# DLRM tower with a CIN: the rotated rows' load moved to the next step, and a pair's replication cut into three transfers

## What was changed

The three transfers that fill x0rot for chunk n are issued by ScalarE's queue at item 3 of the step whose layer 0 uses them (step n - 1) instead of at item 23 of the step before. A pair of x0rep is filled by three transfers instead of two: the pair's first block of rows goes to partitions 32 to 95 (before 0 to 63), its second to 0 to 31 and to 96 to 127 (before 64 to 127). The weights are laid out to match, and the semaphore counts 48 for a pair instead of 32.

```diff
--- before.py
+++ after.py
@@ -43,6 +43,7 @@
 CHUNK = LANES * P
 CHUNKS = BT * Q
 ROT = 3
+PARTS = ((32, 96, 0), (0, 32, 1), (96, 128, 1))
 ROWS0 = ROT * F
 ROTATIONS = list(range((F + 1) // 2))
 T0 = -(-len(ROTATIONS) // ROT)
@@ -57,7 +58,7 @@
 SPREAD_PLACE = 6
 TRANSPOSE_PLACE = 13
 STACK_PLACE = 18
-ROT_PLACE = 23
+ROT_PLACE = 3
 DIRECT1_PLACE = 2
 RELU2_PLACE = 1
 MAPS1_PLACE = 5
@@ -360,10 +361,10 @@
 
                         sp.wait_ge(s_prod, upto(c, at(c, 2, j)))
                         sp.nop(nofuse=True)
-                    for i in range(2):
+                    for lower, upper, i in PARTS:
                         rows = x0rows[parity, 4 * j + 2 * i:4 * j + 2 * i + 1, :]
-                        rows = bass.AP(rows.tensor, rows.offset, [[0, HALF], [1, 2 * CHUNK]])
-                        sp.dma_start(pair(parity, j)[HALF * i:HALF * (i + 1), :, :].rearrange("p b n -> p (b n)"),
+                        rows = bass.AP(rows.tensor, rows.offset, [[0, upper - lower], [1, 2 * CHUNK]])
+                        sp.dma_start(pair(parity, j)[lower:upper, :, :].rearrange("p b n -> p (b n)"),
                                      rows).then_inc(s_rep[j], 16)
 
             def spill(t):
@@ -572,7 +573,7 @@
                         chunk, parity = c - 1, (q + 1) % 2
                 if j == 0:
                     dve.wait_ge(made, 2 * (c + 1))
-                dve.wait_ge(s_rep[j], 32 * (chunk + 1))
+                dve.wait_ge(s_rep[j], 48 * (chunk + 1))
                 nc.vector.tensor_tensor(out, pair(parity, j), twice(maps), ALU.mult) \
                     .then_inc(s_prod, 1)
 
@@ -694,8 +695,8 @@
                     if k == place(items, STACK_PLACE) and ahead:
                         stack_copy(c + 2)
                         store_rows(act, c + 2, q % 2)
-                    if k == place(items, ROT_PLACE) and ahead:
-                        rotations(act, c + 2, q % 2)
+                    if k == ROT_PLACE and more and not first:
+                        rotations(act, c + 1, (q + 1) % 2)
                     if k == head + DIRECT1_PLACE:
                         relu_direct(ps_z1, 1, 0, q % 2, s_direct1)
                     if k == head + RELU2_PLACE and not first:
@@ -936,8 +937,9 @@
 
         full = np.zeros((2 * T1, HALF, S), f32)
         full[:F] = w
-        by_half = full.reshape(I1, 2, 2, HALF, S).transpose(0, 2, 1, 3, 4)
-        return np.ascontiguousarray(by_half.reshape(T1, P, S).transpose(1, 0, 2))
+        by_half = full.reshape(I1, 2, 2, HALF, S).transpose(0, 2, 1, 3, 4).reshape(T1, 2, HALF, S)
+        parts = [by_half[:, i, np.arange(lower, upper) % HALF] for lower, upper, i in sorted(PARTS)]
+        return np.ascontiguousarray(np.concatenate(parts, axis=1).transpose(1, 0, 2))
 
 
     swap = np.r_[HALF:S, 0:HALF]
```

## The computation

```python
e = stack([tbl_f[ids[:, f]] for f in range(39)], axis=1)      # B=2048, F0=39, D=16
x0 = xk = e
for idx, (W, b) in enumerate(params):                         # W: (39, fk, 128); fk = 39, 64, 64
    z = relu(einsum('bhd,bkd,hks->bsd', x0, xk, W) + b[None, :, None])
    if idx != 2:
        xk = z[:, :64, :]; direct.append(z[:, 64:, :])
    else:
        direct.append(z)
z = sum(concatenate(direct, axis=1), axis=-1)                  # (B, 256)
h = relu(concatenate([z, dense_ctx], axis=1) @ W_top1 + b_top1)
y = relu(h @ W_top2 + b_top2) @ W_top3
```

## The kernel as it stood

| | |
|---|---|
| time, median of 3 runs | 3149.96 us (3137.16 to 3150.29) |
| profiled execution | 3165.39 us, span 3163.3 us |
| granted TensorE clock, mean | 0.908 |
| busy: TensorE / VectorE / ScalarE / GpSimd | 2570.1 / 2187.2 / 1407.8 / 2131.0 us |
| moved by DMA | 466.03 MB, mean 147 GB/s |
| q1 (x0rep) / q10 (x0rot, stores) | 47.2% / 17.6% of 16 DMA engines' span |
| chain that ended last: DMA into x0rep / VectorE | 41% / 25% of the span |

### Its profile

One profiled execution on the slowest core, in us unless ns is written; L12 is line 12 of the kernel. 1 busy time (PEld: TensorE's weight loads), 2 busy tenths in 40 slices (PEclk: granted clock), 3 DMA queues, 4 the chain that ended last, 5 costly groups with the idle time before them and its releaser, 6 DMA issues.

```text
span 3163.3 us, 34929 instructions
## 1 busy us (share of the span) xinstructions
PE 2570.1 (81%) x8424; PEld 1622.1 (51%) x8424; DVE 2187.2 (69%) x1943; ACT 1407.8 (45%) x1571; POOL 2131.0 (67%) x1332
## 2 busy tenths in 40 slices
PE   0687887798788788788788878779778788878889
PEld 0454554455555455455555555455455555555555
DVE  0577677677677677668668667767767767766872
ACT  1353444444344354444445344444434445444444
POOL 6576676676776776677677667667667677665560
PEclk9898899898898898899899889889889889889899
DMA  3776776676676676676677677677667667667650
GB/s 87 168 161 139 154 169 141 144 174 144 142 171 145 140 170 147 143 165 153 140 162 158 139 155 164 140 149 168 143 142 172 141 149 171 144 144 165 159 129 0
DMA packets 154033, 466.03 MB, mean 147 GB/s; under 512 B 44920, under 2 KB 59384, under 8 KB 146301
## 3 DMA queue, kind: packets, MB, share of 16 engines
q1 hardware_dynamic: 119334, 348.33, 47.2%
q10 hardware_dynamic: 14632, 111.63, 17.6%
q0 software_dynamic: 19968, 5.15, 1.8%
HBM read 455.13 MB, written 9.84 MB: 147 GB/s over the span
## 4 chain that ended last, share of the span: by engine, by line
DMA 41%; DVE 25%; issue 12%; PE 8%; SPq 8%; DVEq 1%; ACT 0%; POOL 0%; ACTq 0%; POOLq 0%
DMA x0rep<-x0rows 41%; DVE prod L576 8%; SPq L366 7%; DVE lo L319 7%; DVE prod L556 6%; DVE ps_v L576 4%; PE ps_z L779 3%; PE ps_z L791 2%; PE ps_z L818 2%; DVEq L575 0%; DVEq L290 0%; PE maps L889 0%; PE ps_v L889 0%; PE ps_z L907 0%; PE ps_z L870 0%
## 5 line engine op out<-in xcount | busy, mean ns | idle before, releaser
L319 POOL TENSOR_TENSOR lo<-prod,hi 128x1024 fp32r<-128x1024 f32 x576 | 1375.0, 2389 | 824.6 <-ACT hi L676 777.7
L576 DVE TENSOR_TENSOR prod<-x0rep,maps 128x1024 f32<-128x1024 f32 x896 | 1066.5, 1214 | 754.0 <-DMA x0rep<-x0rows 740.3
L791 PE MATMUL ps_z<-lo,w_hi 128*128 128x512 f32 x1920 | 787.9, 499 | 451.2 <-DVE lo L319 415.7
L676 ACT ACTIVATE hi<-prod 128x1024 fp32r<-128x1024 f32 x576 | 609.4, 1058 | 1157.8 <-DVE prod L576 1141.9
L779 PE MATMUL ps_z<-prod,w_sb 128*128 128x512 f32 (+1 forms) x2176 | 1106.4, 642 | 14.9 <-DVE prod L556 14.9
L818 PE MATMUL ps_z<-hi,w_lo 128*128 128x512 f32 x1920 | 827.1, 431 | 64.9 <-ACT hi L676 63.2
L818 PE MATMUL ps_z<-hi,w_hi 128*128 128x512 f32 x1920 | 764.0, 398 | 0.0
L791 PEld LDWEIGHTS ps_z<-lo,w_hi 128*128 128x128 f32 x1920 | 376.0, 202 | 730.3 <-DVE lo L319 449.9
L447 POOL DMA_INDIRECT emb<-tbl,ids_sb x624 | 598.6, 959 | 125.8 <-issue 89.5
L779 PEld LDWEIGHTS ps_z<-prod,w_sb 128*128 128x128 f32 (+1 forms) x2176 | 449.7, 207 | 407.8 <-issue 350.0
L676 ACT ACTIVATE hi<-ps_v 128x1024 fp32r<-128x1024 f32 x384 | 393.1, 1024 | 337.0 <-DVE ps_v L576 322.5
(11 more groups left out here) (54 smaller groups left out, 399.6 us busy)
## 6 DMA issues: line engine op xcount, KB each, us to landing
x0rep<-x0rows SPq DMA_DIRECT2D x1280, 256.0 KB, 5.6
x0rot<-x0rows ACTq DMA_DIRECT2D x186, 546.0 KB
emb<-tbl,ids_sb POOLq DMA_INDIRECT x624, 7.0
x0rows<-x0stack ACTq DMA_DIRECT2D x62, 78.0 KB
x0rows<-x0stack ACTq DMA_DIRECT2D x62, 42.0 KB
x0rep<-w_split SPq DMA_DIRECT2D x1, 1920.0 KB, 8.0
logits<-logit SPq DMA_DIRECT2D x15, 128.0 KB, 20.3
x0rep<-logits SPq DMA_DIRECT2D x1, 1920.0 KB, 7.8
```

What stands on the lines that cost most here:

```text
L319: op(lo[:, split_slot(q, c, k, LOS), :, :], product_of(q, c, k), hi[:, split_slot(q, c, k, HIS), :, :].bitcast(F32), ALU.subtract).then_in ...
L576: nc.vector.tensor_tensor(out, pair(parity, j), twice(maps), ALU.mult) \
L676: nc.scalar.activation(hi[:, split_slot(q, c, k, HIS), :, :], product_of(q, c, k), ACT.Copy).then_inc(s_hi, 1)
L791: last = nc.tensor.matmul(z[:, :], w_hi[:, row, i, :], lo[:, lo_slot, i, :], start=False, stop=j == I1 - 1 and i == 1)
```

## Expected

It took transfers into x0rep to bound the kernel around the border between chunk steps: 3150 us, less 310 us for pair 6 landing earlier, plus 30 us for issuing, gives 2870 us, between 2740 and 3050.

## Measured

The kernel now needs 18.7% less time.

The changed kernel takes 2553.34 us (2546.55 to 2576.49, 4 runs) against 3150.12 us; the ratio is 0.8126 with a 95% interval of 0.8071 to 0.8182. Its profiled span is 2553.2 us at a granted TensorE clock of 0.997 (before 0.908).

The account below looks back on a forecast made before the run.

Parts of the forecast that it names:

- pair 6 waits behind the rotation: Border of chunk steps: rotation issued amid seven pairs' transfers; VectorE stands 11.42 us before pair 6's product.
- 5 us a step, 310 us in all: Border of chunk steps: with the rotation issued later, pair 6 lands 5 us earlier in 62 steps, 310 us off.
- the forecast's own sum: Whole kernel: 3150 us, less 310 us for pair 6 landing earlier, plus 30 us for issuing, gives 2870 us.
- The 0.6 MB that were to share the engines with the rotation, 2 us: Seven pairs' transfers: 0.6 MB left when the rotation is issued 13 us after their first issue, about 2 us.
- and little for more: Whole kernel: TensorE, 2570 us busy, and VectorE, 2187 us busy, leave room for the gain, little beyond it.
- The 30 us for issuing half as many transfers again: SP queue: 21 issues take 14.6 us against 11 in 7.67 us; costs 0.5 us a step, 30 us.
- The strongest way to the other side: SP queue's issuing paces pairs 0 to 6, 0.7 us lost a step, 3195 us; slower has chance 0.08.
- That the rotation would not become a wait at its new place: Next step's layer 0: rotation still has about nine products, some 12 us, before its use, so no wait.

## Review

### Why the forecast had the mechanism right and the gain much too small

**The main cause.** VectorE needs seven pair tiles (x0rep, 512 KB each, filled by the SP queue) at the start of each step, and waited for the last of them, pair 6. The rotation's three transfers (x0rot, 1.68 MB a step, ScalarE's queue) stood in the middle of these seven, although the rotation itself was wanted some 30 us after its issue. With only the place of the rotation changed the kernel took 2586.55 us against 3153.19: 567 us, or 9.1 us in each of 62 steps. With only the transfers and partitions of the pairs changed it took 3084.23 us, 69 us less than before, and on top of the moved rotation they brought 28 us (2586 to 2558). That bytes did it and not the mere presence of a second queue's transfers is shown by the kernel that left the rotation at its old place, with the same number of transfers and packets, and cut each transfer to three of seven tiles: the same 123 waits for pairs came to 315.2 us instead of 740.3, and 427 us came off.

**The forecast that pair 6 waits behind the rotation** was right. Its last transfer, issued at 1497.06, just before the rotation's three, took 21.56 us to land, and VectorE's waits for pairs were 740.3 us of the span; they are 41.5 us in the changed kernel.

**The term that failed: 5 us a step, 310 us in all.** The forecast priced the rotation's 1.68 MB at 238 GB/s, 7.0 us, a rate read in the window from 1500 to 1502 of the kernel before, and took 2 us off for the bytes of the pairs that would still share the engines with it. Measured, the place alone was worth 9.1 us a step, even after a new wait for the rotation, described below, had taken some of it back. The price was too low: with four of seven tiles left out at the old place, 427 us went with 59.43 MB, which is 139 GB/s, and at 139 GB/s the 1.68 MB are worth 12 us. With 12 us for 7, the forecast's own sum, 62 steps by 10 us off and 30 us on, would have given 2560 us. That is said in hindsight, with a price from a run. In the trace of the kernel before the rate depends on the window: 169 GB/s from 1498 to 1518, which gives 9.9 us, and 136 GB/s from 1506 to 1518, while VectorE waited, which gives 12.3 us; up to 1516 that last stretch has some 160 GB/s and then two microseconds with 16. All of them lie well below 238. The rate must be read over the whole stretch up to the landing, not in one window where the engines look best.

**Two readings of the forecast were short.** It took 1489.99 as the first issue of the seven pairs, from a row that the start of its window had cut; the first is at 1488.22. So the rotation's new place is 15.2 us behind the first issue and not 13, and in the changed kernel the engines had moved 3.8 MB in the 16 us from 1494 to 1510 (windows of 226 and 247 GB/s), about all of the seven pairs' 3.67 MB. The 0.6 MB that were to share the engines with the rotation, 2 us, were mostly through. This error goes the same way as the other, and is the smaller one.

**Why that stretch is slow** is not settled. A part of it is the rotation's own: in the changed kernel, from 1512 to 1518, with no pair in flight, it moved about 179 GB/s at a DMA share of 0.81. The Trainium skill, page "DMA: Bandwidth & Descriptors", section "Why a DMA increments its semaphore by 16 and not by 1", says that a transfer from SP or ScalarE uses the largest number of engines up to 16 that divides its slowest dimension, which for the rotation's 39 partitions would be 13 of 16. The packets agree. On the SP queue 640 transfers more brought 10,240 packets more for the same bytes, 16 each; on ScalarE's queue the 14632 packets are exactly 39 and 13 for each of 186 rotation transfers, and 39 and 13 and 21 and 7 for each of 62 pairs of stores of 39 and 21 rows. With 16 at the end of each it would be 15934. Whether leaving three engines out makes the stretch slow is not shown, since no run changed the number of partitions.

**That TensorE and VectorE left room "and little for more"**, beside a low end of the range at 2740 us, was wrong. The 2570 us of TensorE before hold matmuls at a clock that the stalls themselves had lowered: after a stall, two busy microseconds held 4 matmuls at a granted clock of 0.50, and 10 a little later at 1.00. With the stalls the mean clock is 0.908; without them it is 0.997 and the same 8424 matmuls take 2411 us. The page "TensorE: Matmul & The Clock Gate" of the Trainium skill, section "The HAM clock gate", gives the same two levels, 1.2 and 2.4 GHz, and ties the lower to idleness; the trace agrees, with a mean of 0.52 granted in the 8 us after TensorE had run dry. A busy time taken while the clock is low is no floor.

**The 30 us for issuing half as many transfers again** was not there. With the rotation moved, three transfers a pair on the old partitions took 2585.89 us and two took 2586.55. The forecast had scaled 11 issues in 7.67 us to 14.6 us for 21; but those 7.67 us hold waits for products between the issues, and the 21 took 12.05 us. The strongest way to the other side, in which issuing on the SP queue becomes what paces the pairs and the kernel takes 3195 us, rested on this and didn't come about.

**What the forecast gave no worth at all was the partitions.** With the same number of transfers, 32 to 95 for the first block and the two outer quarters for the second cut the time of the SP queue's packets from 1461 to 1344 us of all sixteen engines, and the kernel's by 28 us. The Trainium skill, page "SBUF — State Buffer", section "Door 1: The DMA port swizzle", states that bit 6 of the partition number chooses between the two ports of a cluster, so that a block on partitions 0 to 63 reaches half of the ports and, by that rule, one on 32 to 95 all of them. The fall of packet time by 8% agrees in direction; the load of a port is not in these traces.

**That the rotation would not become a wait at its new place** was wrong in a small way: VectorE's waits for x0rot went from three at the start, 62.9 us, to 64 and 147.2 us. In the kernel with only the place changed they were 160.8 us. With six of seven tiles left out there they were 61.3 us, and the kernel took 2524.62 us, so that at its new place the rotation still costs some 60 to 70 us.

**What stands now.** TensorE is probably what bounds the changed kernel: between 1200 and 1800 us it is busy for 584.8 of 600 us at full clock. With six of seven tiles of the rotation left out it was busy for 592.8 of 600, and the kernel was faster, so there is a little room below the changed kernel's time, and little more. No run here gave TensorE less work, and the profile follows the chain that ended last through only 14% of the changed kernel's span, so this isn't shown.

### What to carry to other kernels

A transfer that isn't needed soon may still set the time, if it is issued among those that are; issue it after the urgent ones, as late as its own use allows. Price it at the mean rate of the whole stretch up to the landing that the engine waits for, and count a stalled TensorE's busy time at full clock before you call it a floor.

### What the runs showed of the hardware

- With the rotation's transfers of 39 partitions in flight beside the pairs' the engines moved 169 GB/s from 1498 to 1518 us, and 136 GB/s at a share of 0.73 in the last 12 us of it; four tiles of seven less of it were worth as much as at 139 GB/s. By itself the rotation went at about 179 GB/s and a share of 0.81. Windows in which little but the pairs was in flight have 243 to 253 GB/s at a share of 1.00 to 1.06 (changed kernel, 1502 to 1510).
- A transfer of 39 partitions has 13 packets beside those of its rows, one of 21 partitions 7, and one of 32 or 64 partitions 16 (14632 packets on ScalarE's queue; 10,240 more for 640 transfers more on SP's).
- The same bytes on partitions 32 to 95, 0 to 31 and 96 to 127 took 8% less packet time than on 0 to 63, 64 to 95 and 96 to 127 (1344 and 1461 us), while three transfers instead of two for the same bytes took no more (56.6% of the span both times).
- After a stall, TensorE's granted clock was 0.50, and two busy microseconds held 4 matmuls instead of 10.
